# Exponential buffers begun at the third, masks of small score tiles on VectorE, and a written order of work

### What does this kernel compute?

```python
mod = (_silu(c) @ wmod).reshape(4, 6, 1, -1)        # sa, ca, ga, sb, cb, gb
h = _layernorm(x) * (1 + ca) + sa
# attention
scores = Q @ K.T / sqrt(8) + lam * (tanh(Q) @ J) @ tanh(K).T
probs  = softmax(where(causal, -inf, scores))
x = x + ga * ((probs @ V) @ Wo.T + bo)
h = _layernorm(x) * (1 + cb) + sb
# each token goes to one of 8 experts (argmax of h @ centroids.T)
y = h + relu(ln(h) * g[e] + b[e] @ W1[e].T + b1[e]) @ W2[e].T + b2[e]
x = x + gb * (alpha * y + (1 - alpha) * h)          # alpha = sigmoid of the best score
```

### Which lines change?

The exponentials of unit u go to buffer (u + 2) mod 4 instead of u mod 4, and ScalarE waits for the folded bias before its ninth exponential instead of before its first. In all groups but the very first, small tiles have no mask matmul; VectorE takes a masked maximum for each head of the chunk, straight into `maxima`. The order and the places of the items, once one sequence for all groups with computed places, are written out for each kind of batch and each group (`ORDER`, with other sequences of chunks), as are the places of the products (`VALUES_AT`), the evacuations of the output (`OUT_AT`) and ScalarE's other steps (`STEPS_AT`). Score banks are assigned over all batches in one run instead of starting again with each kind of batch.

```diff
-        block_max = sb("block_max", [P, 2, HG, 4, 4])
+        block_max = sb("block_max", [P, HG, 4, 4])
...
-        SEQ = [("m", 1, k) for k in range(EARLY, NM)] + [("m", 2, 0), ("m", 2, 1), ("T", 1, 0)] + \
-              [("m", 2, k) for k in range(2, EARLY)]
...
+        ORDER = dict(
+            first=(
...
+                ((0, "m", 1, 19), (2, "m", 1, 9), (4, "m", 1, 16), (6, "m", 1, 7), (9, "m", 1, 15), (12, "m", 1, 13), (15, "m", 2, 0),
+                 (17, "m", 2, 3), (18, "m", 1, 14), (21, "m", 1, 8), (23, "m", 1, 10), (25, "m", 1, 11), (27, "m", 1, 12), (27, "m", 1, 17),
+                 (30, "m", 1, 6), (32, "m", 1, 20), (34, "m", 1, 18), (36, "m", 1, 21), (38, "m", 2, 1), (40, "T", 1, 0), (43, "m", 2, 5),
+                 (44, "m", 2, 4), (46, "m", 2, 2),),
...
+        OUT_AT = dict(first=((22, 16), (22, 12), (22, 4), (19, 3)), middle=((17, 0), (18, 4), (28, 11), (28, 9)), last=((17, 0), (27, 3), (28, 2), (24, 4)))
...
+        by_blocks = lambda k, group: group == 0 and CHUNKS[k][1] < 4
...
-            act.wait_ge(b1_ok, 1)
-
...
-                            a.activation(PT[:, u % EB, h, off:HALF], PS[:, 4 + n % SB_, off:HALF], ACT.Exp).then_inc(exp_ok, 1)
+                            if b * NG + g == 0 and n == 2 * HG:
+                                act.wait_ge(b1_ok, 1)
+                            a.activation(PT[:, (u + 2) % EB, h, off:HALF], PS[:, 4 + n % SB_, off:HALF], ACT.Exp).then_inc(exp_ok, 1)
...
-                    if t >= 4:
+                    if not by_blocks(k, group):
                         continue
                     diag = PS[:, place + (n - P) // HALF, at + (n - P) % HALF:at + (n - P) % HALF + P]
                     last = mm(diag, after[:, :], identb[:, :], start=False, stop=True, skip_group_check=True)
...
+                if not by_blocks(k, group):
+                    for i, h in enumerate(heads):
+                        at = i // per_bank(t) * HALF + i % per_bank(t) * n
+                        part = flat_src[:, at:at + n]
+                        last = v.tensor_tensor_reduce(out=part, in0=part, in1=mask[:, S - n:S], scale=1.0, scalar=-3e38, op0=ALU.add, op1=ALU.max,
+                                                      accum_out=maxima[:, place, h * TB + t:h * TB + t + 1])
...
+                    if group == 0:
+                        v.tensor_reduce(maxima[:, place, :].rearrange("p (h t) -> p h t", h=HG)[:, :, 0:4], block_max[:, :, :, :], AX.X, ALU.max)\
+                            .then_inc(row_max, 1)
+                    else:
+                        dve.sem_inc(row_max, 1)
```

More of the change, by code:

```diff
@@ L202, in build @@
         HALF_END = {max(u for u, (qc, _) in enumerate(UNITS) if qc == q): q for q in range(2)}
-        LAG = 2
         W_PARTS = 4
@@ L213, in build @@
         EARLY = 6
-        STEPS = 33
         per_bank = lambda t: max(1, HALF // ((t + 1) * P))
@@ L217, in build @@
         chunk_cols = lambda k: len(CHUNKS[k][0]) * (CHUNKS[k][1] + 1) * P
-        SEQ = [("m", 1, k) for k in range(EARLY, NM)] + [("m", 2, 0), ("m", 2, 1), ("T", 1, 0)] + \
-              [("m", 2, k) for k in range(2, EARLY)]
         PREP = ("X0", "X1", "Q0", "Q1", "K0", "K1", "V0", "V1", "J0", "J1")
-        PREP_AT = tuple(10 + (37 * k) // 20 for k in range(len(PREP)))
         FIRST = [("P", 0, PREP.index(step)) for step in ("X0", "X1", "K0", "K1", "Q0", "Q1", "J0", "J1", "V0", "V1")] + [("m", 0, k) for k in range(NM)] + \
@@ L233, in build @@
         MOMENTS, POOL_MOMENTS = 5 + 3 * NEWTON, 6 + 4 * NEWTON
[L234 to L245, removed]
@@ L247, in build @@
-        SIGMOID_IN = dict(middle=(2, 9), last=(1, 9))
-        PLACES = dict(
-            first=(
[4 rows of a table removed]
-            middle=(
[4 rows of a table removed]
-            last=(
[3 rows of a table removed]
-                ()))
-        VALUES_AT = dict(
-            first=(
[4 rows of a table removed]
-            middle=(
[4 rows of a table removed]
-            last=(
[4 rows of a table removed]
-        def schedule(body, prep, post, last):
-            groups, n = [], 0
[L286 to L297, removed]
+        ORDER = dict(
+            first=(
[17 rows of a table added]
+            middle=(
[21 rows of a table added]
+            last=(
[16 rows of a table added]
@@ new lines, in build @@
+        VALUES_AT = dict(
+            first=((7, 13, 13, 18, 29, 29, 36, 39, 42, 45, 45, 56),
[3 rows of a table added]
+            middle=((6, 9, 16, 16, 22, 26, 29, 33, 40, 44, 44, 51),
[3 rows of a table added]
+            last=((11, 17, 17, 17, 24, 27, 38, 38, 44, 44, 44, 52),
[3 rows of a table added]
+        OUT_AT = dict(first=((22, 16), (22, 12), (22, 4), (19, 3)), middle=((17, 0), (18, 4), (28, 11), (28, 9)), last=((17, 0), (27, 3), (28, 2), (24, 4)))
+        STEPS_AT = dict(
+            first=((4, "rows", 0), (4, "rows", 1), (7, "rows", 2), (10, "rows", 3), (13, "rows", 4), (13, "rows", 5), (13, "rows", 6), (13, "rows", 7),
+                 (27, "tanh_q", 0), (37, "first_q", 0), (38, "tanh_k", 0), (42, "first_tanh_k", 0), (43, "first_k", 0), (45, "first_j", 0),),
+            middle=((0, "rows", 0), (0, "rows", 1), (3, "rows", 2), (5, "rows", 3), (6, "rows", 4), (7, "rows", 5), (9, "rows", 6), (9, "rows", 7),
+                 (25, "tanh_q", 0), (28, "first_q", 0), (33, "tanh_k", 0), (34, "first_tanh_k", 0), (36, "first_k", 0), (38, "first_j", 0),
+                 (92, "norm_x0", 0), (95, "norm_x1", 0), (133, "norm_h0", 0), (154, "norm_h1", 0), (129, "sigmoid", 0),),
+            last=((63, "norm_x0", 0), (63, "norm_x1", 0), (89, "norm_h0", 0), (106, "norm_h1", 0), (94, "sigmoid", 0),))
@@ L298, in schedule, with numbered @@
+        def numbered(body):
+            groups, n = [], 0
+            for g, row in enumerate(ORDER[body]):
+                assert [it[0] for it in row] == sorted(it[0] for it in row)
                 items = []
-                for m, (kind, ahead, k) in enumerate(seq):
-                    items.append((n, slots[m], kind, (g + ahead) % NG, ahead, k))
+                for at, kind, ahead, k in row:
+                    items.append((n, at, kind, (g + ahead) % NG, ahead, k))
                     n += kind != "D"
@@ L303, in schedule @@
             return groups, n
-        BODIES = dict(first=schedule("first", True, STATS_AT, False), middle=schedule("middle", True, POST_AT, False), last=schedule("last", False, POST_LAST, True))
+        BODIES = {body: numbered(body) for body in ORDER}
+        BODY_OF = ("first",) + ("middle",) * (B - 2) + ("last",)
         N0 = len(FIRST)
@@ L331, in banks @@
             at, had, out_ = 0, [None] * 4, []
-            for i, (kind, k) in enumerate(seq):
+            for i, kind, k in seq:
                 wide = 2 if kind == "m" and wide_chunk(k) or k == "C" else 1
@@ L340, in banks @@
             return out_
-        BANKS = {body: banks([(it[2], it[5]) for items in groups for it in items if it[2] != "D"])
-                 for body, (groups, _) in BODIES.items()}
-        FIRST_BANKS = banks([(kind, k) for kind, _, k in FIRST])
+        every = [((b, it[0]), it[2], it[5]) for b in range(B) for items in BODIES[BODY_OF[b]][0] for it in items if it[2] != "D"]
+        BANKS = dict(zip([it[0] for it in every], banks(every)))
+        FIRST_BANKS = banks([(i, kind, k) for i, (kind, _, k) in enumerate(FIRST)])
         TAIL_BANKS = ((0, None), (1, None), (0, 0), (1, 1), (0, 2), (0, 4))
@@ L364, in build, with freed @@
             TAIL_AT.setdefault(n_, []).append(step_)
[L366 to L372, removed]
+        def freed(b, i):
+            before = BANKS[b, i][1]
+            by_act = lambda m: BY_ACT[BODY_OF[m[0]]][m[1]]
+            dve_was = [m for m in before if m is not None and not by_act(m)]
+            act_was = [m for m in before if m is not None and by_act(m)]
+            dve_value = max(dve_use(BODY_OF[m[0]], *m) for m in dve_was) + 1 + MB_ if dve_was else dve_use("first", 0, 0) + MB_ if None in before else None
+            act_value = max(act_use(BODY_OF[m[0]], *m) for m in act_was) + 1 if act_was else None
             return dve_value, act_value
+        by_blocks = lambda k, group: group == 0 and CHUNKS[k][1] < 4
         def first_freed(i):
@@ L378, in first_freed @@
             return (max(before) + 1 + MB_ if before else None), None
-        def unit_of(body, g, kind, k):
-            return next(it[1] for it in BODIES[body][0][g] if it[2] == kind and it[5] == k) // HG + 1
         T_FIRST = FIRST.index(("T", 0, 0))
@@ L985, in norm_h1 @@
                 post_norm(b, row_tile, h_tile, 4, h_moments).then_inc(pay_ok, 1)
[L987 to L997, removed]
-                    steps.setdefault(SIGMOID_IN[body], []).append((3, sigmoid, -1))
-                    for name, which in (("x", (norm_x0, norm_x1)), ("h", (norm_h0, norm_h1))):
-                        g, u = NORMS_AT[body][name]
-                        for n, step in enumerate(which):
```

(57 more changed lines are left out.)

### What does the profiler show before the change?

One profiled execution on the slowest core, in us unless ns is written; L12 is line 12 of the kernel. 1 busy time (PEld: TensorE's weight loads), 2 busy tenths in 40 slices (PEclk: granted clock), 3 DMA queues, 4 the chain that ended last, 5 costly groups with the idle time before them and its releaser, 6 DMA issues.

```text
span 725.1 us, 15082 instructions
## 1 busy us (share of the span) xinstructions
PE 652.2 (90%) x5199; PEld 347.9 (48%) x5199; DVE 541.5 (75%) x1248; ACT 497.1 (69%) x1182; POOL 256.6 (35%) x340
## 2 busy tenths in 40 slices
PE   3658899999999989999999899998999999898793
PEld 2344335444444444444444444443544328887693
DVE  6969667988976789887667888868888703898452
ACT  1522388867889866777988487976677888657581
POOL 2004717500201753614139234220271302466643
PEclk9977699999999999999999999999999999999997
DMA  8466661415403250624405234516222656423400
GB/s 228 132 215 226 273 187 46 160 60 164 126 17 118 77 187 2 190 79 157 129 15 163 101 97 127 168 63 174 76 73 76 197 168 178 133 83 107 145 28 10
DMA packets 56211, 89.86 MB, mean 124 GB/s; under 512 B 11025, under 2 KB 26925, under 8 KB 55880
## 3 DMA queue, kind: packets, MB, share of 16 engines
q1 hardware_dynamic: 50484, 79.01, 34.9%
q0 software_dynamic: 3392, 7.90, 3.0%
q10 hardware_dynamic: 2260, 2.00, 0.9%
HBM read 50.07 MB, written 36.86 MB: 120 GB/s over the span
## 4 chain that ended last, share of the span: by engine, by line
PE 58%; DVE 13%; DMA 8%; POOL 7%; ACT 4%; issue 4%; SPq 4%; ACTq 1%; DVEq 0%; POOLq 0%
PE PS L1304 15%; PE PS L1273 14%; PE PS L1233 12%; PE PS L1366 3%; PE PS L1355 3%; DVE PS L1723 3%; PE PS L1308 3%; DMA arenaB<-r_den 3%; ACT arenaA L1054 2%; DMA q_parts<-arenaB 2%; DVE arenaB L1401 2%; PE PS L1170 2%; POOL arenaA L712 1%; SPq L409 1%; POOL arenaA L704 1%
## 5 line engine op out<-in xcount | busy, mean ns | idle before, releaser
L1054 ACT ACTIVATE arenaA<-PS 128x512 f32<-128x512 f32 (+3 forms) x768 | 329.9, 497 | 120.9 <-PE PS L1308 79.8
L1723 DVE CUSTOM_DVE_ANT_0 PS<-PS,mask 128x1024 f32<-128x1024 f32 (+3 forms) x256 | 260.6, 1037 | 74.0 <-PE PS L1233 71.9
L1304 PE MATMUL PS<-arenaA 99*128 99x512 bf16 (+3 forms) x768 | 215.6, 331 | 2.6 <-ACT arenaA L1054 1.0
L1233 PE MATMUL PS<-arenaA 96*128 96x512 bf16 (+3 forms) x768 | 194.9, 336 | 12.0 <-DVE block_max L1730 3.6
L1273 PE MATMUL PS<-arenaA,Vs 128*9 128x512 f32 (+3 forms) x1536 | 153.3, 490 | 1.1 <-ACT OT L1035 0.7
L1304 PEld LDWEIGHTS PS<-arenaA 99*128 99x128 bf16 x768 | 72.6, 98 | 165.3 <-ACT arenaA L1054 107.4
L1730 DVE TENSOR_REDUCE block_max<-PS 128x8 f32<-128x1024 f32 (+1 forms) x96 | 100.2, 1044 | 15.5 <-PE PS L1238 15.2
L1308 PE MATMUL PS<-after,identb 128*128 128x128 bf16 x512 | 104.7, 221 | 0.0
L1233 PEld LDWEIGHTS PS<-arenaA 96*128 96x128 bf16 x768 | 67.8, 100 | 71.2 <-DVE maxima L1723 20.5
L871 POOL DMA_INDIRECT out_dram<-arenaA x46 | 46.3, 1006 | 77.0 <-DVE arenaA L1401 73.6
L1104 ACT ACTIVATE arenaA<-PS,b1p 128x128 f32<-128x128 f32 x184 | 52.9, 373 | 25.5 <-PE PS L1355 25.5
(11 more groups left out here) (220 smaller groups left out, 690.0 us busy)
## 6 DMA issues: line engine op xcount, KB each, us to landing
arenaA<-k_parts SPq DMA_DIRECT2D x96, 128.0 KB, 2.7
arenaA<-q_parts SPq DMA_DIRECT2D x93, 128.0 KB, 2.6
o_raw<-OT SPq DMA_DIRECT2D x32, 256.0 KB, 2.4
arenaA<-by_expert SPq DMA_DIRECT2D x31, 192.5 KB, 3.5
q_parts<-arenaB SPq DMA_DIRECT2D x18, 256.0 KB, 3.6
k_parts<-arenaB SPq DMA_DIRECT2D x18, 256.0 KB, 3.9
arenaA<-in_L_ffn_W_dram SPq DMA_DIRECT2D x2, 2048.0 KB, 11.4
w_turned<-arenaA SPq DMA_DIRECT2D x2, 2048.0 KB, 7.0
```

The source lines that it names most:

```text
L1054: a.activation(PT[:, u % EB, h, off:HALF], PS[:, 4 + n % SB_, off:HALF], ACT.Exp).then_inc(exp_ok, 1)
L1233: last = mm(PS[:, place + c0 // HALF, at:at + c1 - c0], SQ(g, h)[0:KROWS, t * P:(t + 1) * P], SK(g, h)[0:KROWS, c0:c1], start=(at == 0), s ...
L1304: last = mm(bank[:, off:HALF], SK(g, h)[0:MROWS, kb * P:(kb + 1) * P], SQ(g, h)[0:MROWS, qc * HALF + off:(qc + 1) * HALF], start=True, sto ...
L1723: v.tensor_tensor_reduce(out=src, in0=src, in1=mask[:, S - n:S], scale=1.0, scalar=-3e38, op0=ALU.add, op1=ALU.max, accum_out=maxima[:, pl ...
```

### What were the times without the change?

| what | before |
|---|---|
| time, median of 3 runs (lowest, highest) | 729.98 us (727.5, 730.58) |
| the profiled execution: its time, its span | 726.89 us, 725.1 us |
| TensorE busy | 652.2 us, 90% |
| VectorE busy | 541.5 us, 75% |
| ScalarE busy | 497.1 us, 69% |
| L1238, TensorE's masks of small tiles (256) | 50.7 us |
| L1730, VectorE's maxima of small tiles (96) | 100.2 us |
| L1735, the fold of block maxima (16) | 3.5 us |
| L1723, VectorE's masked maxima of large tiles (256) | 260.6 us |
| L1054, ScalarE's exponentials (768) | 329.9 us |

### What was predicted before the run?

The prediction took TensorE to bound the kernel between the start and the last group, with VectorE just behind. From 730 us it took 3 for the bias wait and 14 for masks, added 2 for group ends: 715 us, range 701 to 729.

### Did it help?

The edit saved 2.9% of the run time.

The kernel takes 706.6 us (median of five, 705.9 to 709.72) against 729.77 us before (median of five, 727.5 to 730.58): ratio 0.9705, 95% interval 0.968 to 0.973, which is about 21.5 us less (the two medians differ by 23.2). The profiled execution took 709.72 us with a span of 708.0 us, the longest of the five.

A forecast was written before the change was run, and what follows sets the result against it.

The forecast's parts named there:

- TensorE as the limit: Between the start and the last group, shortening TensorE's stream shortens the kernel while VectorE stays below it; TensorE busy throughout 160 to 190 us.
- Nothing for the new order: The rewritten order of items was credited with no gain of its own, only with keeping VectorE's queue filled.
- The masks, 14 us at a pace of 0.06 us each: In fifteen of sixteen groups, sixteen mask products leave TensorE, saving 0.96 us a group, 14 us in all.
- the way to the other side: VectorE becomes the limit and TensorE waits for score banks and maxima: about 741 us; slower by over 0.5% given 0.13.
- VectorE's cost, 1.3 to 3.5 us a group: Masked maxima and accumulator reads add this to VectorE, taking it from 26.4 to 28 to 30 of 30 us.
- The later wait for the folded bias, 3 us: At the start, exponentials begin near 81.5 us and eight of 0.54 us run before the bias is there, saving 3 us.
- The sum: Whole kernel: 730 - 3 - 14 + 2 = 715 us; faster by over 0.5% given 0.72.
- a group-end loss of 2: At group ends, 2 us of the gain was taken off for lost time.

### Why was the prediction right in its range and wrong in part of its reasons?

The main cause of the 21.5 us is the written order: how scores, chunks (the query-key products whose row maxima VectorE takes), products with the values and the work of other batches are interleaved on TensorE, VectorE and ScalarE. With the masks of small tiles put back on TensorE and all else as changed the kernel took 717.4 us (ratio 0.9854, interval 0.9818 to 0.989), 10.6 us less than before; with the masks moved and the order left as before it took 730.0 us (1.0019, 1.0002 to 1.0035), no gain at all. The other 11 us come from the masks, and only in the new order. The run with the order alone also keeps the later wait for the bias, whose own worth could not be told from nothing, and the new assignment of score banks, which no run separates.

- **TensorE as the limit, because it was busy 30.00 of 30 us in a stretch of attention: this step misled.** What shortened TensorE's stream was to shorten the kernel; yet in the old order the masks left TensorE and the kernel took 730.0 us. The stretch lies in the first batch, and later ones are not so full: 26.99 of 30 us at 250 to 280. Matmul records also overlap, and they cover waits. In the eleven groups from the second batch on (groups 4 to 14) the kernel before held 2949 matmuls in 368 us; with the new order and the masks still on TensorE the same 2949 took 346 us, at a mean clock of 1.00 in both. Of these 22 us, 12.2 had been gaps between matmul records and 9.8 were inside the busy time. The waits of weight loads hinted at it ahead of time, but not at its size: the scores' weights waited 68.9 us for exponentials in those groups, and still 60.1 in the new order. The Trainium skill, "Perfetto Trace Analysis", section "Identifying the Most-Contended Engine", says that the matmul busy share is no good measure of how near a kernel is to its limit, because the instructions are pipelined; this trace agrees, with 354.67 of 368 us busy and 22 us to be had.

- **Nothing for the new order: the step that failed.** It was put at zero. In the eleven groups it was worth 22 us; in the first batch, which holds the first four groups, it cost 13 us (124.4 to 137.2) with the masks on TensorE and 8 with them moved (some 2 us of each only because the first exponential begins earlier). With the first batch alone back in the old order the kernel took 700.7 us (0.9622, 0.9572 to 0.9673) against 706.6. Part of the 22 us can be named from the traces: the output projection of the batch before stood 3.2 us in each of two groups behind VectorE, which had just waited for the reciprocals of the softmax sums to be loaded. In the first of them the load went out 9.2 us into the group before the change (258.02, group start 248.8) and 3.8 us into it after (256.86, 253.07; also 3.8 with the masks on TensorE), and the wait went from 6.4 us in the two to 0.6. The rest is spread over many short waits. Which entries of the order do it was not isolated; with only the products and evacuations of batches two to four put back to their old places the kernel took 745.8 us (1.0196, 1.0124 to 1.0267), so the places of the products and those of the other items do not work apart.

- **The masks, 14 us at a pace of 0.06 us each: right in kind, but conditional, and mis-sized.** In the new order they bring 1.5% +- 0.4, 11 us; in the old one nothing. There VectorE's longer work made chunks wait 21.7 us for a score bank in the eleven groups, against 11.0 + 3.6 before. With the mask products kept on TensorE and VectorE's work added, the old order took 735.8 us (1.0117, 1.0042 to 1.0192): VectorE's part alone costs 8.5 us, with an interval from 3 to 14, about what TensorE's part brings. The prediction named this mechanism (TensorE waiting for banks that VectorE holds) as the way to the other side, and also said that VectorE keeps up only if the written order fills its queue; it was saved by that order, which it valued at nothing. Its 741 us for that side is 715 + 26, which still counts the 14 us that it calls lost; by its own words it would be about 755. The Trainium skill, "Perfetto Trace Analysis", section "Matmuls", advises to rotate matmul groups through several PSUM banks so that reading one overlaps the next group's matmuls; the runs agree, and add that four rotating banks hid VectorE's reads only as far as the order spread the chunks (10.5 us of waits in the new order, 21.7 in the old, with the same masks).

- **VectorE's cost, 1.3 to 3.5 us a group: too high.** The new masked maxima took 7.6 us a group of busy time without the reads of the accumulator, near the 7.8 forecast from the wider ones. All of VectorE's busy time went from 293.5 to 303.4 us in the eleven groups when the masks moved within the new order, 0.9 us a group: the reads lie under the next instruction.

- **The later wait for the folded bias, 3 us: mis-sized.** Eight exponentials were to run before the bias was there. Only one did, at 82.75 us instead of the 81.5 forecast; the next two began at 84.85, when the last operation on the bias, at 84.66, was already running, because TensorE computed a chunk of the next group between the first scores. With the old wait and buffers put back the kernel took 709.1 us (0.9737, 0.9703 to 0.9772), not distinguishable from 706.6, and group 1 began 0.3 us later. In the old order of the first batch the later wait may be worth about 2 us, going by when group 4 began (206.9 us with it, 209.0 before); no run of its own shows that.

- **The sum.** 715 us missed by 8: too much for the masks (14 for 11) and the wait (3 for about nothing), a group-end loss of 2 that no run measured, and nothing for an order worth 10.6. That the total came so near is in part luck: the two terms that were too high stood in for over half of the one that was left out.

### What carries over to other kernels?

When a change moves work between engines and also rewrites the order, price the order too: look over whole batches for the gaps and waits of the busiest engine (for TensorE those of its weight loads too), for an order can win some of them; here it took nearly all of the 13.3 us of gaps and 9 of the 68.9 us for which weight loads waited for exponentials. Work taken off an engine turns into a wait if the engine that takes it over holds a shared buffer longer; the interleaving has to be re-timed for the new durations, all streams together, and a half-changed order can be worse than both, as it was here (745.8 us). An order tuned for the steady part can lose at the start, where transfers are not yet ahead: look at the groups one by one.

### What did the runs show of the hardware?

Two pauses in the first batch were followed by a lower granted clock: after stretches in which TensorE's matmul records filled 4.76 and 4.24 of 7 us, the mean fell to 0.57 for 8 and 4 us, which means most of that time at 1.2 instead of 2.4 GHz. The wait of 4.5 us in group 0 stood in a group that became 5.3 us longer (40.1 to 45.4) although it had fewer matmuls; that the lower clock has a part in it is argued, not shown by a run of its own. With the first batch in the old order both the pauses and the falls were absent, so that run does not part them.

VectorE's masked maximum over one head costs 0.326 us at 128 columns and 0.722 at 512, and its accumulator read 0.14 us on record; yet 240 such pairs in place of 90 plain maxima and 15 folds raised busy time by only 15.2 us within the new order (537.8 to 553.0), since a read overlaps the next instruction: at 80.21 us of the changed kernel both begin.
